# Another order of TensorE's work inside one image of an additive-attention loop

## The diff under test

In `image(b)`, TensorE's order of work in one image, three things move. The contraction of rounds 0 and 1 comes right behind the builds of rounds 2 and 3, the values' products of image b-2 come behind the build of round 4, and the preparation of later pairs comes behind the build of round 5. Before, the order was: builds 2 and 3, values, build 4, contraction, preparation, build 5. No instruction is added or removed, and the order of the other engines stays.

```diff
--- before.py
+++ after.py
@@ -1546,15 +1546,14 @@
                     contract(b - 1, RND - 2)
                 build(b, 2)
                 build(b, 3)
-                if b > 1:
-                    values(b - 2)
-                if b:
-                    build(b, 4)
                 contract(b, 0)
                 if b == 0:
                     pe.wait_ge(S["h2"], PAIRS)
                     attention_input(2)
-                    build(b, 4)
+                build(b, 4)
+                if b > 1:
+                    values(b - 2)
+                build(b, 5)
                 if b == 1:
                     attention_products(2)
                 if b == 2:
@@ -1566,7 +1565,6 @@
                 if b == 4:
                     pe.wait_ge(S["h3"], 3)
                     attention_products(3)
-                build(b, 5)
                 contract(b, 2)
                 if b == 0:
                     build(b, 6)
```

## The computation

```python
q = jnp.einsum('bld,du->blu', inputs, Wt)          # units: 32
k = jnp.einsum('bld,ud->blu', inputs, Wx)
beta = jnp.tanh(q[:, :, None, :] + k[:, None, :, :] + bh)
alpha = jnp.einsum('bqku,u->bqk', beta, Wa[:, 0]) + ba[0]
a = jax.nn.softmax(alpha, axis=-1)
c_r = jnp.einsum('bqk,bkd->bqd', a, inputs)
```

## Baseline

| what | value |
|---|---|
| time, median of 3 runs | 320.12 us (318.93 to 320.19) |
| time of the profiled execution | 317.83 us |
| span of the profiled execution | 316.1 us |
| TensorE busy (PE) | 273.3 us, 86% |
| VectorE busy (DVE) | 203.0 us, 64% |
| ScalarE busy (ACT) | 150.9 us, 48% |
| GpSimd busy (POOL) | 98.6 us, 31% |
| mean granted TensorE clock | 0.977 of full speed |

### Its profile

One profiled execution on the slowest core, in us unless ns is written; L12 is line 12 of the kernel. 1 busy time (PEld: TensorE's weight loads), 2 busy tenths in 40 slices (PEclk: granted clock), 3 DMA queues, 4 the chain that ended last, 5 costly groups with the idle time before them and its releaser, 6 DMA issues.

```text
span 316.1 us, 7008 instructions
## 1 busy us (share of the span) xinstructions
PE 273.3 (86%) x2838; PEld 153.0 (48%) x2838; DVE 203.0 (64%) x630; ACT 150.9 (48%) x233; POOL 98.6 (31%) x96
## 2 busy tenths in 40 slices
PE   0479899889999889989988879899999899879990
PEld 0137656667865333334333325455555456544660
DVE  0058887947686766775886862356656568746676
ACT  1014111044624822323233255999989899585510
POOL 8727166013531700010010025043455346120055
PEclk9999999999999999999999978999999999997997
DMA  7999800000000000000000100010001000000001
GB/s 211 320 282 233 213 0 2 2 2 5 3 3 0 2 0 0 2 0 3 9 9 2 19 1 3 0 21 2 2 3 20 0 3 3 0 2 0 2 13 37
DMA packets 10435, 11.35 MB, mean 36 GB/s; under 512 B 8170, under 2 KB 8429, under 8 KB 10147
## 3 DMA queue, kind: packets, MB, share of 16 engines
q1 hardware_dynamic: 9168, 8.06, 10.9%
q10 hardware_dynamic: 803, 2.40, 2.2%
q0 software_dynamic: 432, 0.45, 0.8%
HBM read 10.66 MB, written 0.69 MB: 36 GB/s over the span
## 4 chain that ended last, share of the span: by engine, by line
PE 54%; DVE 20%; ACT 14%; issue 7%; DMA 3%; POOL 1%; ACTq 1%; POOLq 0%; DVEq 0%
PE ps L234 50%; ACT SP_ L539 9%; DMA xP<-in_patches_dram 3%; DVE mx L756 2%; DVE up_sb L934 2%; DVE up_sb L939 2%; DVE mx L755 1%; DVE stat L614 1%; ACT SP_ L466 1%; DVE yrec L782 1%; DVE mv L620 1%; ACT LQ_ L563 1%; DVE Z L657 1%; PE ps L1522 1%; PE ps L1240 1%
## 5 line engine op out<-in xcount | busy, mean ns | idle before, releaser
L234 PE MATMUL ps<-TA,w 64*128 64x384 f32 (+1 forms) x240 | 54.9, 533 | 4.8 <-DVE up_sb L934 2.0
L539 ACT ACTIVATE SP_<-ps 128x1152 f32<-128x1152 f32 x50 | 53.7, 1130 | 9.7 <-PE ps L234 9.5
L308 POOL TENSOR_TENSOR rstd<-rstd,mhalf 96x4 f32<-96x4 f32 (+1 forms) x17 | 20.3, 1193 | 121.2 <-DVE rstd L625 121.0
L481 ACT ACTIVATE up_sb<-ps 128x384 f32<-128x384 f32 (+1 forms) x44 | 21.5, 490 | 50.4 <-PE ps L234 49.7
L359 POOL TENSOR_TENSOR up_sb<-xP 128x1152 f32<-128x1152 f32 x14 | 29.4, 2118 | 39.3 <-DVE mT L994 35.1
L234 PE MATMUL ps<-SP_,c 128*32 128x192 f32 x768 | 38.8, 336 | 0.6 <-ACT SP_ L539 0.6
L234 PE MATMUL ps<-RH,LQ_ 102*128 102x384 bf16 x150 | 33.1, 341 | 3.4 <-ACT SP_ L539 1.9
L234 PEld LDWEIGHTS ps<-TA,w 64*128 64x128 f32 (+1 forms) x240 | 20.0, 184 | 23.0 <-issue 7.2
L234 PEld LDWEIGHTS ps<-SP_,c 128*32 128x32 f32 x768 | 22.0, 111 | 14.7 <-issue 8.1
L939 DVE TENSOR_TENSOR up_sb<-up_sb,ps 128x384 f32<-128x384 f32 (+1 forms) x33 | 18.3, 554 | 11.9 <-PE ps L234 6.1
L234 PE MATMUL ps<-up_sb,c 128*64 128x192 f32 (+1 forms) x176 | 24.0, 352 | 2.1 <-DVE up_sb L939 2.0
(11 more groups left out here) (244 smaller groups left out, 453.8 us busy)
## 6 DMA issues: line engine op xcount, KB each, us to landing
LQ_<-in_rep_dram SPq DMA_DIRECT2D x8, 576.0 KB, 20.6
w<-in_w_dram ACTq DMA_DIRECT2D x1, 1361.5 KB, 12.1
c<-in_c_dram SPq DMA_DIRECT2D x1, 1181.0 KB, 16.4
xP<-in_patches_dram SPq DMA_DIRECT2D x3, 256.0 KB, 4.5
xP<-in_patches_dram ACTq DMA_DIRECT2D x3, 256.0 KB, 7.6
out_dram<-Y SPq DMA_DIRECT2D x8, 48.0 KB, 1.6
sel<-in_sel_dram POOLq DMA_DIRECT2D x1, 352.0 KB, 7.4
qrows<-qp SPq DMA_DIRECT2D x8, 36.0 KB, 2.0
```

The source lines that it names most:

```text
L234: return nc.tensor.matmul(out_, lhsT, rhs, start=start, stop=stop, **k)
L308: nc.gpsimd.tensor_tensor(part, part, mhalf[:, 0:tiles], ALU.pow).then_inc(S["rstd"], 1)
L481: nc.scalar.activation(silu[0:rows, m % 2, :], ps[0:rows, 3 * (m % 2), 0:CW], ACT.Silu).then_inc(S["silu"], 1)
L539: nc.scalar.activation(TH[:, r % 4, :, :], src, ACT.Tanh).then_inc(S["tanh"], 1)
```

## Forecast, written ahead of the run

The prediction took TensorE, almost never idle in the tanh images, as the bound, with a late contraction soon stopping ScalarE too. Waits of 4.3 us plus 1.7 us for late keys gave 6.0 us more, 326.1 us, 8 in 10 between 322.5 and 328.8.

## Timing with the edit

Run time went up by 1.4%.

The changed kernel takes 324.24 us (median of 4 runs, 322.43 to 325.31) against 319.52 us for the kernel before (4 runs, 318.10 to 320.19): a ratio of 1.0141, 95% interval 1.0093 to 1.0189. The ratios of the experiments are to runs of the kernel before that were made alongside them (medians 319.35 and 320.39 us).

The account below looks back on a forecast made before the run.

Parts of the forecast that it names:

- The contraction comes next and has to stand still for the shift: In image 6, TensorE reaches the contraction of rounds 0 and 1 at 251.55 us, the shift ends at 252.35: 0.8 us wait.
- This costs 0.8 us in each of six images: Images 2 to 7, TensorE's order closed from image to image: 4.8 us, less 0.5 for slack, 4.3 us.
- slack: In image 6, the second contraction ends at 255.86 us, the tanh needing it starts at 256.32; 0.5 us taken off the loss.
- The tanh of round 4 starts no earlier: In image 6, its inputs come at 254.3 us against 254.28, so ScalarE's wait of 0.52 us is not won.
- The context and the key copies come late: Values' products about 2.5 us later delay context and VectorE's key copies; openings of images 4 and 6 lose 1.7 us together.
- The strongest way to the other side: Shift done in time frees round 4's tanh by up to 0.5 us in six images: 317 us; faster by over 0.5%: 0.05.

## Review

### Why the prediction was right, and where it was too large

The main cause of the 4.5 us is the place of the values' products. The contraction of rounds 0 and 1 overwrites the bank of scores and must wait until VectorE has shifted the scores of the image before (L977). The old order filled this time with the values' products and build 4. The new order leaves TensorE idle for 0.6 us in each of six images (3.7 us of waits for the shift in the trace, none before), and adds the context late, so that in two of these images the first builds of the next pair of images wait for key copies on VectorE, 1.4 us more in all. With the values' products alone put back ahead of the contraction, and the rest of the change kept, the kernel took 318.7 us, a ratio of 0.998 to the kernel before (0.995 to 1.002), and the six images took 59.07 us against 63.88 in the changed kernel and 59.43 before.

- The contraction comes next and has to stand still for the shift: right. With the maximum ahead of the shift taken twice, 0.6 us more of work, five images (2, 3, 4, 6 and 7) of the changed kernel became 3.1 us longer (the sixth had a lower clock) and all six images of the kernel before only 0.33 us. With the maximum left out in the changed kernel, and the scores shifted by a constant, the wait vanished and the same five images took 49.11 us, against 49.10 us in the kernel before and 52.18 us in the changed one.
- This costs 0.8 us in each of six images, 4.3 us after 0.5 us of slack: right in kind, too large. The late shift and what goes with it cost 3.0 us (4.45 less 1.5 for the late keys): waits of 3.7 us, less what images 4, 6 and 7 made up for. The slack was about right: images 6 and 7 made up for 0.5 us together in their second half, where TensorE had been waiting for ScalarE. Two other things made the difference. First, the start of the wait was read from the row of weight loads. Before the change, in image 6, they begin at 251.55 us for the values' products, but the matmuls of builds 2 and 3 still ran:

```profile
250.50 1.38 PE L234 MATMUL ps<-RH,LQ_ 102*128 102x384 bf16 x6
```

  They end at 251.88. In the changed kernel the weight loads are idle for 0.98 us there and the matmuls for 0.62 us; only the second is lost, so six waits were put 1.1 us too high. Second, the preparation behind build 5 saves time in image 4, which grew by 0.35 us only. With the preparation alone put back ahead of build 5 in the changed kernel that image took 0.72 us more, 0.38 us of it a wait for the late context. The sum had no term for it.
- The tanh of round 4 starts no earlier: right, 0.56 us of idle time on ScalarE ahead of it against 0.52 us. The contraction came earlier in the order, but late by its wait, and build 4 stood behind it.
- The context and the key copies come late, and the openings of images 4 and 6 lose 1.7 us together beyond the shift: right, with 1.5 us in all: from the contraction of rounds 2 and 3 to the opening behind it the changed kernel took 0.77 us more in image 3 and 0.70 us more in image 5. The context came 2.4 us later in image 5, as forecast. With the copies made ahead of the context, image 5 was 1.86 us shorter than in the changed kernel; this also took away the 1.09 us that the kernel before had waited. Image 3 gained nothing by it, since the copies were held up there and the context came later still.
- The strongest way to the other side, a gain if the shift were in time, doesn't hold even then: without the maximum the kernel took 320.5 us, a ratio of 1.000 to the kernel before (0.995 to 1.005), and not 317. The wait of 0.5 us ahead of the tanh of round 4 did vanish, but the four images without late keys became only 0.62 us shorter together than in the kernel before. An earlier tanh could give TensorE little: in the kernel before it waited for ScalarE for only 1.1 us in the six images together. The two images with late keys became 0.63 and 1.71 us longer, about 1.0 us of the latter with a lower clock behind the wait.

### What to carry to other kernels

Work that is ready at any time is worth most in front of an instruction that waits for another engine. Before moving it, ask what the instruction behind it will then wait for, and take the length of that wait from the matmul rows, since the weight loads ran ahead of them here (0.98 us of idle time against 0.62 us). And follow the moved result to its consumers: here a product that came 2.4 us later delayed copies that were queued behind it on VectorE and had nothing to do with it.

### What the runs showed of the hardware

Two copies of 32 x 384 bf16 elements from SBUF to SBUF take 0.42 us together on VectorE when GpSimd is idle, 0.24 us each. With the key copies made ahead of the context, they fell under GpSimd's additions of 128 x 1152 elements. In image 3 the first alone took 2.18 us; it began 0.05 us behind the start of that addition and ended 0.11 us behind its end, and the second took 0.24 us. In image 5 the first began 0.32 us behind the start of an addition, took 2.06 us and again ended 0.11 us behind its end. Not all of VectorE's work was held: the shift (L977), which reads PSUM, ran under the addition before, at 226.07 us, and took its usual 0.86 us. The Trainium skill, "SBUF — State Buffer", section "Who interferes with whom", says that VectorE and GpSimd share one pair of SBUF ports as an exclusive lock, which a copy of this kind can need, and that the one that comes second is fully blocked. The trace agrees: both times the copy lasted until 0.11 us behind GpSimd's instruction, whenever it had begun.

TensorE's clock can fall behind a wait of this loop. In four kernels the opening of image 6 had waited 1.8 us for the key copies. In two of them (the changed kernel itself and the one with the preparation put back) the granted clock stayed at 1.00; in the other two (the changed kernel with the maximum taken twice and with no maximum) it fell, to 0.60 in the mean, and with it most matmuls of the next 4 us ran at the lower level of 1.2 GHz. The stretch behind the wait in the changed kernel with the maximum taken twice (busy us of the five engines with their instruction counts, granted clock, DMA share, GB/s):

```profile
247.50:254.40 6.90, 5.11 (x69) 3.19 (x69) 3.18 (x9) 5.14 (x6) 1.35 (x1) 1.00 0.01 2
254.40:258.60 4.20, 4.20 (x53) 2.31 (x52) 0.68 (x3) 1.93 (x2) 0.24 (x1) 0.60 0.00 0
```

One contraction took 2.15 us there and not 1.18, and four transposes 1.09 us and not 0.64, which made most of the 1.4 us that this image was longer. Why two executions kept the full clock after the same wait stays open.
